# Expert sums and hidden blocks shared out anew in a joined feed-forward and attention stage

**Profiler page.** How to read it: one execution, slowest core, us unless ns; L and a number is a source line. 1 busy time by engine, 2 the same in 40 slices (tenths; PEclk the granted TensorE clock), 3 DMA queues, 4 the chain that set the end, 5 groups by cost and what they waited for, 6 DMA issues and landing times. The chain is left out here.

```text
span 3029.0 us, 44581 instructions
## 1 busy us (share of the span) xinstructions
PE 2480.0 (82%) x13859; PEld 1594.6 (53%) x13859; DVE 1667.1 (55%) x4392; ACT 1050.4 (35%) x2062; POOL 1337.6 (44%) x1662
## 2 busy tenths in 40 slices
PE   0799699999999778867979959887878878748865
PEld 0477466666666445554447746554545445427333
DVE  2676433333333467764366754676667667741655
ACT  0455222222222155532235525544445444310211
POOL 0233388850000155642423326886778777710231
PEclk9899699999999879987989969998989998755775
DMA  7000000000000030001200000000000000022000
GB/s 175 1 1 1 1 1 1 0 2 0 0 0 0 0 90 2 2 1 51 62 1 1 1 1 1 1 1 1 1 0 1 1 1 1 1 56 56 0 0 28
DMA packets 48881, 41.11 MB, mean 14 GB/s; under 512 B 11681, under 2 KB 38059, under 8 KB 48715
## 3 DMA queue, kind: packets, MB, share of 16 engines
q1 hardware_dynamic: 45555, 32.69, 4.2%
q10 hardware_dynamic: 3120, 6.29, 0.6%
q0 software_dynamic: 48, 0.13, 0.0%
HBM read 36.74 MB, written 2.36 MB: 13 GB/s over the span
## 5 line engine op out<-in xcount | busy, mean ns | idle before, releaser
L1235 DVE TENSOR_TENSOR big_b<-big_b,psum 128x512 f32<-128x512 f32 x256 | 176.0, 688 | 428.8 <-PE psum L1190 373.0
L1179 PEld LDWEIGHTS psum<-big_a,big_b 128*128 128x128 f32 x2048 | 268.6, 192 | 121.5 <-issue 121.5
L1210 ACT ACTIVATE big_b<-psum 128x512 f32<-128x512 f32 x256 | 153.0, 598 | 514.4 <-PE psum L1188 514.4
L470 POOL TENSOR_TENSOR all_rstd<-all_spread,minus_half 128x4 f32 x56 | 56.4, 1041 | 554.1 <-DVE all_spread L434 554.0
L1188 PE MATMUL psum<-xnT,big_a 128*128 (+1 forms) x512 | 264.0, 597 | 9.0 <-PEq L1041 9.0
L1179 PE MATMUL psum<-big_a,big_b 128*128 128x128 f32 x2048 | 269.6, 275 | 0.0
L1190 PE MATMUL psum<-xnT,big_a 128*128 (+1 forms) x512 | 262.7, 595 | 0.0
L1888 POOL TENSOR_TENSOR big_a<-big_a 128x512 f32<-128x512 f32 x133 | 174.4, 1311 | 192.0 <-DVE big_a L1862 191.8
L738 POOL TENSOR_TENSOR big_b<-big_b 128x960 f32<-128x960 f32 x64 | 114.6, 1791 | 308.0 <-DVE big_b L712 308.0
L1637 PEld LDWEIGHTS psum<-big_b,big_a 128*128 128x128 f32 x1600 | 218.7, 206 | 48.5 <-issue 47.2
L1637 PE MATMUL psum<-big_b,big_a 128*128 128x128 f32 x1600 | 231.8, 292 | 0.0
(11 more groups left out here) (355 smaller groups left out, 5044.7 us busy)
## 6 DMA issues: line engine op xcount, KB each, us to landing
big_b<-expert_weights SPq DMA_DIRECT2D x64, 128.0 KB, 3.1
big_a<-kernel_pad SPq DMA_DIRECT2D x8, 1024.0 KB, 9.7
big_a<-in_L_ffn_w_gate_dram ACTq DMA_DIRECT2D x1, 2048.0 KB, 11.8
big_a<-in_L_ffn_w_up_dram ACTq DMA_DIRECT2D x1, 2048.0 KB, 17.2
out_dram<-x SPq DMA_DIRECT2D x8, 256.0 KB, 2.3
big_a<-in_L_ffn_down_w_dram SPq DMA_DIRECT2D x1, 1536.0 KB, 8.2
big_b<-in_ctx_dram SPq DMA_DIRECT2D x1, 1440.0 KB
wq<-in_L_xattn_Wq_dram SPq DMA_DIRECT2D x2, 256.0 KB, 4.1
```

Source lines behind the costliest of these rows:

```text
L1179: ins = pe.matmul(sum_bank[order.index(e) % SUMS][:, j * P:(j + 1) * P], hidden[c % HIDDEN][r, j * P:(j + 1) * P], parts[c][2][r, :], star ...
L1210: act.activation(acted[c % 2], gate_bank[c % 2][:, :], ACT.Silu).then_inc(silu_ok.sem, 1)
L1235: dve.tensor_tensor(hidden[c % HIDDEN], acted[c % 2], up_bank[c % 2][:, :], ALU.mult).then_inc(h_ok.sem, 1)
```

**Starting point.**

| what | before |
|---|---|
| median of three runs | 3025.91 us (3025.69 to 3036.37) |
| profiled execution: its own time, span of its trace | 3030.69 us, 3029.0 us |
| busy over the whole span: TensorE, VectorE, ScalarE, GpSimd | 82%, 55%, 35%, 44% |
| busy from 1810 to 2645 us (joined stage): TensorE, VectorE, ScalarE, GpSimd | 686.96, 554.19, 380.50, 618.21 us of 835 |
| busy from 1080 to 1340 us (16-head attention): the same | 208.16, 188.30, 145.64, 153.37 us of 260 |
| granted clock in these two stretches | 0.90, 0.92 |

**Task.**

```python
# layer 1 attention, 16 heads of 8
attn = softmax(clip(q @ k.T * scale, -10000, 10000))
x = x + tanh(g_xattn[1]) * ((attn @ v).reshape(B, Nq, Cq) @ Wo + bo)
...
# layer 2 feed-forward: 8 experts of 384 and a shared one
for e in range(E):
    gate, up = split(normed @ gate_up_w[e].T, 2)
    out = out + comb[:, e, None] * (silu(gate) * up @ down_w[e].T)
...
# layer 3 attention, 4 heads of 32, from the x that layer 2 leaves
scores = where(vision_mask, Q @ K.T / sqrt(32), -inf)
topv, topi = top_k(scores, 32)
attn_mean = scatter(softmax(topv), topi).mean(axis=heads)
c_t = (attn_mean @ V) * text_mask
scale_in, shift_in = split(c_t @ W_film_in + b_film_in, 2)
```

**Patch.** In the joined stage: even steps (before: every third) make the hidden block on VectorE alone, as (tanh + 1) x gate out of PSUM, then x up. In odd steps ScalarE adds the 1 to the tanh and GpSimd makes one pass (before: two). VectorE scales the expert sums out of PSUM and adds them to x; ScalarE's scaled copy and GpSimd's addition go. ScalarE also makes the masked keys, the negated maximum and the share of each tile. The pieces of the attention move to other steps, and tokens are turned in the bank of the scores. In the 16-head attention the projection comes one iteration later, with two buffers for oT, and its addition to x one more.

```diff
 # attention16
-            oT, inverse, bv_wide = cut(P), cut(P), cut(P)
+            oT, inverse, bv_wide = [cut(P) for _ in range(2)], cut(P), cut(P)
...
 # TensorE
-                        if 0 <= behind:
-                            project(behind)
+                        if 0 <= last:          # last = m - 2
+                            project(last)
...
 # VectorE
                         if ahead < B:
                             clip(ahead, 0)
+                        if 0 <= older:         # older = m - 3
+                            residual(older)
+                        if ahead < B:
                             clip(ahead, 1)
-                        if 0 <= behind:
+                        if 0 <= behind < B:
                             outputs(behind)
-                            residual(behind)
+                    residual(B - 1)
...
 # feed_forward2_attention3
-            END, TAIL = NG * C, NG * C + 9 + 18 + 10
+            END, TAIL = NG * C, NG * C + 12 + 18 + 11
             def on_vector(k):
-                return k % 3 == 0
+                return k % 2 == 0
...
 # tiles_at: first tile of a group 12 steps into the next group, before: 9
 # TensorE
-                            after(pe, prod_ok, k - 1)
+                            if on_vector(k):
+                                after(pe, prod_ok, k - 1)
                             pe.matmul(gate_bank[k % 2][:, :], ...)
+                            if on_vector(k):
+                                hidden_done(pe, k - 2)
+                            else:
+                                after(pe, prod_ok, k - 1)
                             pe.matmul(up_bank[k % 2][:, :], ...)
-                        for a in groups_at(k, 3):
-                            keys(a)
+                        for a in groups_at(k, 7):
+                            turn_tokens(a)
                         for n in tiles_at(k, 3):
                             values(n)
-                        for a in groups_at(k, 6):
-                            turn_tokens(a)
-                        for a in groups_at(k, 7):
+                        for a in groups_at(k, 9):
+                            keys(a)
+                        for a in groups_at(k, 10):
                             queries(a)
                         for n in tiles_at(k, -1):
                             scores(n)
-                        for n in tiles_at(k, 6):
+                        for n in tiles_at(k, 7):
                             turn_probs(n)
-                        for n in tiles_at(k, 7):
+                        for n in tiles_at(k, 8):
                             mix(n)
...
 # ScalarE: gate_sums is gone, keys are masked here
-                        act.copy(k_plain, a_bank[:, 0:GK]).then_inc(plain_ok.sem, 1)
+                        for h in range(HEADS3):
+                            ins = act.activation(kT[:, h, :], a_bank[:, 0:GK], ACT.Copy, scale=head_masks[:, h:h + 1])
+                        act.mul(minus_max, best[:, 0, :, 0], -1.0).then_inc(negated_ok.sem, 1)
...
+                    def shares(n):
+                        act.wait_ge(*inverse_ok(n + 1))
+                        act.activation(share, total, ACT.Copy, scale=tokmask[:, n:n + 1]).then_inc(share_ok.sem, 1)
...
-                            act.copy(product[k % 3], gate_bank[k % 2][:, :]).then_inc(gate_ok.sem, 1)
+                            if not on_vector(k):
+                                act.copy(product[k % 3], gate_bank[k % 2][:, :]).then_inc(gate_ok.sem, 1)
                             act.activation(acted[k % 3], gate_bank[k % 2][:, :], ACT.Tanh, scale=0.5).then_inc(tanh_ok.sem, 1)
+                            if not on_vector(k):
+                                act.activation(acted[k % 3], acted[k % 3], ACT.Copy, bias=1.0).then_inc(plus_ok.sem, 1)
...
 # VectorE
+                    def add_sums(i):
+                        g, e = divmod(i, S)
+                        c = C - 1 if e == E else 3 * e + 2
+                        dve.wait_ge(*d_made(g * C + c + 1))
+                        after(dve, fx_ok, i)
+                        for j in range(G):
+                            rate = half_gate[:, 0:1] if e == E else cw[:, g * G + j, e:e + 1]
+                            ins = dve.scalar_tensor_tensor(out=x[:, g * G + j, :], in0=sum_bank[i % 2][:, j * P:(j + 1) * P], scalar=rate,
+                                                           in1=x[:, g * G + j, :], op0=ALU.mult, op1=ALU.add)
+                        ins.then_inc(fx_ok.sem, 1)
...
                             if on_vector(k):
                                 dve.wait_ge(*tanh_ok(k + 1))
+                                dve.scalar_tensor_tensor(out=product[k % 3], in0=acted[k % 3], scalar=1.0, in1=gate_bank[k % 2][:, :], op0=ALU.add,
+                                                         op1=ALU.mult).then_inc(prod_ok.sem, 1)
                                 dve.wait_ge(*prod_ok(k + 1))
+                                dve.wait_ge(*u_made(k + 1))
                                 after(dve, d_made, k - HIDDEN + 1)
-                                dve.scalar_tensor_tensor(out=hidden[k % HIDDEN], in0=acted[k % 3], scalar=1.0, in1=product[k % 3], op0=ALU.add,
-                                                         op1=ALU.mult).then_inc(hd_ok.sem, 1)
-                        for n in tiles_at(k, 9):
+                                dve.tensor_tensor(hidden[k % HIDDEN], product[k % 3], up_bank[k % 2][:, :], ALU.mult).then_inc(hd_ok.sem, 1)
+                            else:
+                                dve.wait_ge(*u_made(k + 1))
+                                dve.wait_ge(*gate_ok(k + 1 - vector_count(k + 1)))
+                                dve.tensor_tensor(product[k % 3], product[k % 3], up_bank[k % 2][:, :], ALU.mult).then_inc(prod_ok.sem, 1)
+                        if due(k) is not None:
+                            add_sums(due(k))
+                        for n in tiles_at(k, 10):
                             film_in(n)
                         for a in groups_at(k, 4):
                             moments(a)
-                        for a in groups_at(k, 5):
+                        for a in groups_at(k, 6):
                             normalise(a)
...
 # GpSimd: add_sums and mask are gone
-                        pool.tensor_tensor(acted[k % 3], acted[k % 3], product[k % 3], ALU.mult).then_inc(pool_steps.sem, 1)
-                        pool.wait_ge(*pool_steps(k + 1 - vector_count(k + 1)))
-                        pool.tensor_tensor(hidden[k % HIDDEN], acted[k % 3], product[k % 3], ALU.add).then_inc(hp_ok.sem, 1)
+                        pool.tensor_tensor(hidden[k % HIDDEN], acted[k % 3], product[k % 3], ALU.mult).then_inc(hp_ok.sem, 1)
```

More of the change, by code:

```diff
@@ L783, in attention16 @@
             units = [("k", 0), ("q", 0)]
-            for m in range(-1, B + 1):
-                ahead, behind = m + 1, m - 1
+            for m in range(-1, B + 2):
+                ahead, last = m + 1, m - 2
                 if ahead < B:
@@ L789, in attention16 @@
                         units.append(("kq"[ahead % G], ahead // G + 1))
-                if 0 <= behind:
-                    units.append(("o", behind))
+                if 0 <= last:
+                    units.append(("o", last))
             copied = {"q": q_ok, "k": plain_ok, "v": v_ok, "o": x_ok}
@@ L824, in project @@
                         pe.wait_ge(*oT_ok(m + 1))
[L825 removed]
+                        pe.matmul(unit_bank[:, 0:P], oT[m % 2], w["wo"][:, 0, :], start=True, stop=True).then_inc(wo_made.sem, 1)
                     def scores(m):
@@ L865, in _ @@
                     queries(0)
-                    for m in range(-1, B + 1):
-                        ahead, behind = m + 1, m - 1
+                    for m in range(-1, B + 2):
+                        ahead, behind, last = m + 1, m - 1, m - 2
                         if ahead < B:
                             scores(ahead)
-                        if 0 <= behind:
+                        if 0 <= behind < B:
                             if behind == 0:
@@ L955, in outputs @@
                         dve.wait_ge(*pv_made(m + 1))
-                        after(dve, wo_made, m)
+                        after(dve, wo_made, m - 1)
                         chain.then(dve.reciprocal(inverse, oz_bank[:, P:2 * P]))
-                        dve.tensor_tensor(oT, oz_bank[:, 0:P], inverse, ALU.mult).then_inc(oT_ok.sem, 1)
+                        dve.tensor_tensor(oT[m % 2], oz_bank[:, 0:P], inverse, ALU.mult).then_inc(oT_ok.sem, 1)
                     def residual(m):
@@ L970, in _ @@
                     dve.tensor_tensor(w["bo"][:], w["bo"][:], oz_bank[:, 0:P], ALU.add).then_inc(bias_ok.sem, 1)
-                    for m in range(-1, B + 1):
-                        ahead, behind = m + 1, m - 1
+                    for m in range(-1, B + 2):
+                        ahead, behind, older = m + 1, m - 1, m - 3
```

(113 more changed lines are left out.)

19 lines of the change are left out of this document (2 added, 17 removed).

**After the run.** Run time went down by 3.4%.

The changed kernel takes 2927.73 us (median of four runs, 2925.47 to 2929.83) against 3026.78 us (four runs, 3025.69 to 3036.37); the ratio over all runs is 0.9663, 95% interval 0.9646 to 0.9680, and that of the medians 0.967. The profiled execution took 2927.76 us, its trace spans 2925.9 us.

What follows compares the result with a forecast made beforehand. The joined stage was taken as bound by TensorE and its waits for GpSimd and VectorE. 91 us there plus about 20 in the 16-head attention, together 111, gave 2,915 us, range 2,860 to 2,980.

Steps and rivals of the forecast that it cites:

- 91 us to be won in the joined stage: Joined stage: some 166 steps have attention beside them, each 0.55 us shorter, 91 us in all.
- The wait for the averaged probabilities should nearly go, that for the tokens shrink: Joined stage, 400 us: TensorE's 54.9 us wait for GpSimd's probabilities should nearly go, its 24.1 us for VectorE's tokens shrink.
- Both because pieces come one step later and because GpSimd is lighter: Joined stage: probabilities and tokens turned one step later; GpSimd keeps one pass per hidden block in half the steps.
- VectorE lands at 3.4 us, level with TensorE: Joined stage, per step: VectorE's 2.96 us plus 0.15 for combined passes, plus 0.50 for sums, less about 0.22.
- The combined pass: VectorE's hidden-block pass in the joined stage: 0.90 us, in a half instead of a third of the steps, +0.15 a step.
- A step of 3.75 us: Joined stage: with TensorE and VectorE both full and only two banks between them, a step takes 3.75 us, not 3.45.
- The 0.30 us that the forecast added to TensorE's work: Joined stage: the step taken as 3.75 us against TensorE's 3.45, for two full engines with two banks between them.
- The sums, seen only as a load that VectorE can bear: Joined stage: four passes nine times in 25 steps, estimated 0.35 us each, adding 0.50 us a step to VectorE.
- 20 us from the 16-head attention: Projecting a tile later removes TensorE's 25.9 us wait per 25 tiles; other waits return a part, about 20 over 32 tiles.
- The strongest way to end slower: Joined stage: VectorE keeps 1.34 us idle beside 3.4 of work, 4.74 us a step, 3,079 us total; slower had chance 0.07.

**Why the forecast held, and where it missed.**

The forecast was 2,915 us for a measured 2,928, with 91 us to be won in the joined stage and 20 in the 16-head attention. The main cause is as forecast: TensorE stood idle in the joined stage because results came late from GpSimd and VectorE, and most of that idle time went, 0.85 us of a step to 0.32, so that a step takes 3.60 us instead of 4.30; the other 0.16 us is TensorE's own work at a higher granted clock. Taking the parts one by one, the new hidden blocks bring most (60 us of the total), the later turn together with the tokens' move to the scores' bank 32, the small operations on ScalarE 18, a later first tile and order of the tokens together with the 16-head attention 24, and the sums through VectorE take 32 back, some 25 of them in the joined stage and its tail. That the total came so near the forecast is in part luck: the joined stage gave 16 us more than forecast, the 16-head attention 7 less, and the tail and the stages behind, which the forecast left at nothing, took 16.

- *The wait for the averaged probabilities should nearly go, that for the tokens shrink.* It held: 0.59 us of a step (54.9 / 93) became 0.10 (10.7 / 111), and 0.26 became 0.12.
- *Both because pieces come one step later and because GpSimd is lighter.* The two are not simply added. With the later turn undone alone the changed kernel took 2929.2 us, no more than with it: TensorE then waited 28.9 us of 300 for the average instead of 8.3, but 3.0 instead of 13.0 for the tokens. The later turn alone in the kernel before took 3026.7 of 3031.2 us, since the tokens then waited up to 13.6 us for a film product in the same bank; with a bank of their own it was 2998.2 of 3029.9.
- *VectorE lands at 3.4 us, level with TensorE.* This step failed: it is at 3.10, with TensorE at 3.29. The combined pass was priced by one with both inputs in SBUF, 0.90 us; out of PSUM it took 0.683, so VectorE's work on hidden blocks rose by 0.04 us a step and not by 0.15. The sums came to 0.40 us of busy time a step, (40.3 + 4.5) / 111, not 0.50; each pass took 0.343 us where 0.35 was estimated, but consecutive passes overlap. These two terms make 0.21 of the 0.29 us.
- *A step of 3.75 us.* It is 3.60. The 0.30 us that the forecast added to TensorE's work was a guess, and TensorE's idle time came out at 0.32; what missed is TensorE's own work, kept at 3.45 us a step and measured at 3.29. The granted clock rose from 0.91 to 0.97 of 2.4 GHz in this stretch, as it fell to 1.2 GHz behind TensorE's waits and there were fewer of them; the sum had no term for that. So first to last gate product gained 107.5 us and not 91.
- *The sums, seen only as a load that VectorE can bear.* The forecast gave them no price of their own. With the sums alone put back on ScalarE and GpSimd the kernel took 2896.0 us, 32 less: 20.2 us of that between first and last gate product, 4.5 in the tail, 11.8 in the stages behind (by the two traces, which are 36.3 us apart). The last is code that is the same in both, at another granted clock. In the joined stage of the changed kernel VectorE, busy 86% of the steady stretch, was the engine whose list was late, and GpSimd, busy 40%, the one with room: with the sums back ScalarE's wait for VectorE's reciprocal fell from 26.7 to 9.5 us in 300, and TensorE's for the average from 8.3 to 1.2.
- *20 us from the 16-head attention.* It gained 13.3. In 200 us the wait ahead of the projection went from 25.9 us to none, but the values, next in the same bank, then waited 15.0 us for VectorE's addition.
- *Left out.* The tail grew from 93.8 to 103.3 us. The first tile of a group came three steps later, and at the end no gate product is left to hide that behind; the runs bear this out only roughly. With the first tile in its old place the tail took 93.5 to 99.0 us in four kernels, with the later one 98.8 to 103.3 in four. The stages behind grew by 6.5 us, nearly all of it in the feed-forward of layer 3, where the granted clock was 0.81 before and 0.75 after.
- *The strongest way to end slower*, VectorE keeping 1.34 us of idle time a step, didn't come: it kept (400 - 343.96) / 111 = 0.50 us.

**What to carry to other kernels.**

When several engines work through lists in order, price each piece that moves by what the receiving engine has left after all the other moves, and time the pieces one by one: here a 3.4% gain held a part that lost about 1%. A piece put later in the list needs its bank free until then, or the old wait returns under another line (13.6 us for the tokens here, 15.0 us in 200 for the values). Look ahead of the waiting line at the producer's own idle time: 0.2 us in 400 ahead of GpSimd's average meant that the pieces before it in GpSimd's list held it, 13.8 us after the change that it was waiting itself. Then look at those pieces too, as they may have waited in their turn: GpSimd's hidden blocks did, 84.7 us of 400 before the change.

**What the runs showed of the hardware.**

VectorE's combined pass and its scalings were slowed by GpSimd where all their data lay in SBUF; passes with a tensor in PSUM were not, nor were the top-8 operations (0.270 us for a maximum, covered or not). In the kernel before, VectorE's combined pass of 128x512 took 0.693 us on average where GpSimd was busy less than a tenth of it, and 0.970 us where GpSimd covered over four fifths; the product that reads PSUM (L1862) took 0.686 us either way, as did the changed kernel's combined pass out of PSUM (L1879), 0.688. A 128x4 scaling took 0.229 us uncovered and 1.289 us covered. From the timeline of the kernel before (start, length, engine):

```profile
2303.25 1.31 DVE L1848 TENSOR_SCALAR big_a<-big_a,tokmask 128x4 f32<-128x4 f32 x1
2303.27 1.27 POOL L1890 TENSOR_TENSOR big_a<-big_a 128x512 f32<-128x512 f32 x1
...
2304.48 0.67 DVE L1862 TENSOR_TENSOR big_a<-big_a,psum 128x512 f32<-128x512 f32 x1
2304.51 0.59 ACT L1779 COPY big_a<-psum 128x512 f32<-128x512 f32 x1 [1.19 <-PE psum L1699]
2304.64 0.99 POOL L1934 TENSOR_TENSOR wq<-wq,big_a 128x480 f32<-128x480 f32 x1
...
2305.24 0.93 DVE L1867 SCALAR_TENSOR_TENSOR big_a<-big_a 128x512 f32<-128x512 f32 x1
```

The tiny scaling lasts as long as the GpSimd pass that starts with it. The Trainium skill, page "SBUF — State Buffer", section "SBUF: two separate sides", has VectorE and GpSimd take one pair of SBUF ports in turn, for a whole instruction, and counts VectorE operations in its two-port modes, and those with two SBUF inputs while GpSimd reads SBUF, among the ones that need it. For the two-input pass the trace agrees, with 0.970 against 0.693 us, and for the scaling it shows a wait of a whole GpSimd pass; in which mode the scaling ran no trace here shows.

The feed-forward of layer 3, behind the joined stage and the same code in all kernels, took, from its first hidden product to its last addition to x, 141.8 us before, 148.2 after, 141.2 with the sums put back and 150.5 with the later turn and the tokens' bank alone. The granted clock in these stretches was 0.81, 0.75, 0.83 and 0.75, while VectorE's busy time stayed at 89.2 to 89.5 us. So these 9 us go with the granted clock; why it fell more in some kernels, in code that is the same, is not shown. They are a spread on any sum of stages.
